# Graph attention and experts on one core: nodes without edges taken first by the expert stage

## The diff under test

Nodes get a rank: those without edges first, then the others. VectorE works the ranks out at the start of layer 1 with two matmuls for counts; GpSimd scatters (node, position) pairs into a DRAM table `by_rank`, ten columns of 128 in each of layer 1's groups 0 to 7. Layer 2 reads the table back, and during its last groups gathers, normalises and transposes group 0 of the expert stage, whose constants it loads too. The expert stage takes nodes by rank: groups below 8 add the bias in place of a gathered layer-2 row; x is gathered and the output scattered by GpSimd. Position loads of a tail before layer 1 are gone, and the first two groups' position gathers come behind group 2's rows.

```diff
@@ layer 1, GpSimd
+            def place(at, rows):
+                pool.indirect_dma_start(d["by_rank"], bass.IndirectOffsetOnAxis(ap=at, axis=0), rows, None).then_inc(s["placed"], 16)
...
-            positions_in(0, 0)
-            positions_in(1, 1)
-            positions(0, 0)
             def body(g, w, nxt, chain):
-                if nxt:
+                first = isinstance(g, int) and g == 0
+                if nxt and not first:
                     positions(g + 1, 1 - w)
                 if chain:
                     rows_in(g + 2, w)
                     logits_in(g + 2, w)
+                    if first:
+                        positions_in(0, 0)
                     deviations(g + 2, 0)
-                    positions_in(g + 2, w)
+                    if first:
+                        positions_in(1, 1)
+                    else:
+                        positions_in(g + 2, w)
                     deviations(g + 2, 1)
                 if isinstance(g, int) and g == 0:
                     ...
                     ins.then_inc(w2_lo, 1)
+                    ...
+                    positions(0, 0)
+                    positions(1, 1)
+                    ...
+                    positions_in(2, 0)
+                    for t in range(PLACED):
+                        place(rank[:, t:t + 1], node[:, t, :])
+                if not isinstance(g, int):
+                    carried_wait(pool, passed_p, s["placed"], 16 * PLACED * g)
+                    pool.tensor_copy(at_rank, rank[:, bass.ds(PLACED * g, PLACED)])
+                    pool.tensor_copy(at_node, node[:, bass.ds(PLACED * g, PLACED), :]).then_inc(node_made, 1)
+                    carried_wait(pool, passed_p, node_made, g + 2)
+                    for j in range(PLACED):
+                        place(at_rank[:, j:j + 1], at_node[:, j, :])
+                if isinstance(g, int) and g == EG - 3:
+                    for t in range(PLACED * g, HB):
+                        place(rank[:, t:t + 1], node[:, t, :])
@@ layer 2, GpSimd, group EG - 3; ScalarE, VectorE and TensorE follow with token_normalise, token_moments, token_turn
+                    pool.wait_ge(f["table_in"][0], 16)
+                    pool.wait_ge(turned, 6 * (EG - 1))
+                    for t in range(TG):
+                        pool.indirect_dma_start(f["x1"][0][:, t, :], None, a["x"],
+                                                bass.IndirectOffsetOnAxis(ap=f["table"][:, t, 0:1], axis=0)).then_inc(f["x_in"][0][t], 16)
@@ layer 2, sync engine
+                if isinstance(g, int) and g == EG - 3:
+                    sp.wait_ge(s["placed"], 16 * HB)
+                    table_load(0, 0, 2 * TG, 0)
+                    ...
                 for t in range(TG):
                     sp.wait_ge(row_out, 8 * g + 2 * t + 2)
                     sp.dma_start(d["layer2"][bass.ds(g * GE + t * P, P), :], rows[:, t % 2, :]).then_inc(st[t % 2], 16)
+                if isinstance(g, int) and g == 0:
+                    sp.wait_ge(f["consts"], 1)
+                    sp.dma_start(f["graw"][:], a["L0_ffn_gate_w"].rearrange("(k p) e -> p k e", p=P)).then_inc(f["small_in"], 16)
+                    ...
@@ expert stage, GpSimd (the sync engine's loads of x and stores of out are gone)
+                def tile_in(t):
+                    if not first:
+                        carried_wait(pool, passed_p, row_out, 8 * G - 16 + 2 * t + 2)
+                    pool.indirect_dma_start(x1[W][:, t, :], None, a["x"],
+                                            bass.IndirectOffsetOnAxis(ap=stage[:, W, t, 0:1], axis=0)).then_inc(x_in[W][t], 16)
+                    if not alone:
+                        carried_wait(pool, passed_p, turned, 8 * G - 8 + 2 * t + 2)
                         pool.indirect_dma_start(raw[:, t, :], None, d["layer2"], ...)
+                def tile_sum(t):
+                    ...
+                    pool.tensor_tensor(x1[W][:, t, :], x1[W][:, t, :], bias[:] if alone else raw[:, t, :], ALU.add).then_inc(added, 1)
+                for t in range(3):
+                    tile_in(t)
+                for t in range(2):
+                    tile_sum(t)
+                tile_in(3)
+                deviations(pool, f, 2 * G, 0)
+                for t in (2, 3):
+                    tile_sum(t)
+                if not first:
+                    for t in range(TG):
+                        row_store(W, t)
+                deviations(pool, f, 2 * G + 1, 1)
@@ expert stage, VectorE
-            moments(1, 1, 0)
             def body(g, w, first, last):
                 best_two(g)
                 combine(g)
+                if first:
+                    moments(1, 1, 0)
                 if not last:
                     moments(g + 1, 1 - w, 1)
```

More of the change, by code:

```diff
@@ L1246, in _ @@
             keep_busy(4)
+            pe.wait_ge(order, 2)
+            pe.matmul(AS[:, 0:HB], g1[:].rearrange("p a j -> p (a j)")[:, 0:P],
+                      g1[:].rearrange("p a j -> p (a j)")[:, P + HB:P + 2 * HB], start=True, stop=True)
+            pe.matmul(AS[:, P:P + HB], ones, g1[:].rearrange("p a j -> p (a j)")[:, P + HB:P + 2 * HB], start=True,
+                      stop=True).then_inc(counted, 1)
             logits(0, 0)
@@ L1277, in _, with experts_shared, deviations, gat_layer_2 @@
             tail(EG - 1, 5)
-def gat_layer_2(nc, a, d, s):
+ISOLATED = 8
+assert ISOLATED % 2 == 0 and ISOLATED * GE <= N - E and NG * TG == HB
+def experts_shared(nc, ctx, s):
+    k = Kit(nc, ctx, "f_")
+    f = {}
+    f["xt"] = k.sb("xt", [P, 2, 2, KC, GE], F32R)
+    f["x1"] = [s["raw"][:, 0:TG, 0:D], None]
+    f["res"] = s["raw"][:, TG:2 * TG, 0:D]
+    f["raw"] = s["wraw"][:, 0:TG, :]
+    f["bias"] = k.sb("bias", [P, D])
+    f["table"] = k.sb("table", [P, HB, 2], I32)
+    f["stats"] = k.sb("stats", [P, 2, 2, 2, 6])
+    f["mv"] = k.sb("mv", [P, 2, 2, 2])
+    f["rstd"] = k.sb("rstd", [P, 2, 2])
+    f["nmr"] = k.sb("nmr", [P, 2, 2])
+    f["ln_const"] = k.sb("ln_const", [P, 6])
+    f["b1"] = k.sb("b1", [P, FC])
+    f["graw"] = k.sb("graw", [P, KC, EXPERTS])
+    f["gate"] = k.sb("gate", [P, KC, 2, EXPERTS], F32R)
+    f["b2raw"] = s["wraw"][0:96, TG, :]
+    f["spread_f"] = s["wraw"][0:96, TG + 1, 0:P]
+    f["spread_w"] = k.sb("spread_w", [96, P], F32R)
+    f["cpad"] = k.sb("cpad", [P, TG, 96])
+    f["iota_i"] = k.sb("iota_i", [P, EXPERTS], I32)
+    f["iota_f"] = k.sb("iota_f", [P, EXPERTS])
+    f["T"] = [k.ps("p_t0"), k.ps("p_t1")]
+    f["x_in"] = [k.sems(f"s_x{w}_", TG) for w in range(2)]
+    f["table_in"] = k.sems("s_table", 2)
+    for n in ("added", "stat", "mvr", "vv", "pw", "ln", "normed", "turned", "hi_out", "lo_out", "small_in", "consts", "passed"):
+        f[n] = k.sem("s_" + n)
+    return f
+def deviations(pool, f, r, u):
+    rstd, nmr, mv, ln_const = f["rstd"], f["nmr"], f["mv"], f["ln_const"]
+    pool.wait_ge(f["mvr"], r + 1)
+    pool.tensor_tensor(rstd[:, u, :], mv[:, u, :, 1], ln_const[:, 2:4], ALU.add)
+    pool.tensor_tensor(nmr[:, u, :], mv[:, u, :, 0], ln_const[:, 4:6], ALU.mult).then_inc(f["vv"], 1)
+    pool.wait_ge(f["vv"], r + 1)
+    pool.tensor_tensor(rstd[:, u, :], rstd[:, u, :], ln_const[:, 0:2], ALU.pow).then_inc(f["pw"], 1)
+    pool.wait_ge(f["pw"], r + 1)
+    pool.tensor_tensor(nmr[:, u, :], nmr[:, u, :], rstd[:, u, :], ALU.mult).then_inc(f["ln"], 1)
+def gat_layer_2(nc, a, d, s, f):
     with ExitStack() as ctx:
         k = Kit(nc, ctx, "b_")
-        xt = k.sb("xt", [P, 2, 2, KC, GE], F32R)
+        xt = f["xt"]
         raw = s["raw"].rearrange("p (w j) c -> p w j c", w=2)
@@ L1548, in body @@
                     unit_rows(g, w, u)
+                    if isinstance(g, int) and g == EG - 2 and u in (2, 5):
+                        if u == 2:
+                            expert_constants()
+                        token_moments(u // 3)
+                    if isinstance(g, int) and g == EG - 1:
+                        token_low(u)
                     if chain:
@@ L1599, in unit, with token_turn @@
                 mm.then_inc(unit_done, 1)
+            def token_turn(h):
+                pe.wait_ge(f["normed"], h // 2 + 1)
+                pe.wait_ge(agg_done, 6 * EG)
+                wait(pe, f["lo_out"], h - 1)
+                for kk in range(3):
+                    mm = pe.transpose(T[h % 2][:, kk * P:(kk + 1) * P],
+                                      f["raw"][:, h // 2, (3 * (h % 2) + kk) * P:(3 * (h % 2) + kk + 1) * P], s["ident"][:])
+                mm.then_inc(f["turned"], 1)
             def keep_busy(n):
@@ L1621, in body @@
                     unit(g, w, u)
+                    if isinstance(g, int) and g == EG - 1:
+                        token_turn(u)
                     if nxt and u < KC:
@@ L1629, in _, with moe_ffn @@
             groups(pe, body)
-def moe_ffn(nc, a, d, s, out):
+def moe_ffn(nc, a, d, s, f, out):
     with ExitStack() as ctx:
[L1637 to L1641, removed]
-        hid = k.sb("hid", [P, FC, GE])
```

(77 more changed lines are left out.)

229 lines of the change are left out of this document (144 added, 85 removed).

## What the kernel has to compute

```python
def _L0_gnn_ref(x, edge_index, W1, a_src1, a_dst1, b1, W2, a_src2, a_dst2, b2):
    h = gat_layer(x, W1, a_src1, a_dst1, b1, src, dst, heads=8, out_c=96, concat=True)
    h = jax.nn.elu(h)
    return gat_layer(h, W2, a_src2, a_dst2, b2, src, dst, heads=1, out_c=768, concat=False)
def _L0_ffn_ref(x, gate_w, w1, b1, w2, b2):      # 8 experts of 48 hidden units, best 2 of a token
    ...
    h = jax.nn.gelu(jnp.einsum('nd,edh->enh', xf, w1) + b1, approximate=False)
    y = jnp.einsum('enh,ehd->end', h, w2) + b2
    out = jnp.einsum('ne,end->nd', combine, y)
x = x + _L0_gnn_ref(_layernorm(x), edge_index, ...)
x = x + _L0_ffn_ref(_layernorm(x)[None], ...)[0]
```

## Baseline

| | us |
|---|---|
| median of three runs (1733.2 to 1747.13) | 1735.14 |
| the profiled execution | 1740.68 |
| its span | 1739.0 |
| TensorE busy in the span | 1599.8 (92%) |
| VectorE busy | 1080.7 (62%) |
| GpSimd busy | 708.1 (41%) |
| ScalarE busy | 645.4 (37%) |

### Profiler output for the unedited kernel

One profiled execution on the slowest core, in us unless ns is written; L12 is line 12 of the kernel. 1 busy time (PEld: TensorE's weight loads), 2 busy tenths in 40 slices (PEclk: granted clock), 3 DMA queues, 4 the chain that ended last, 5 costly groups with the idle time before them and its releaser, 6 DMA issues. The chain is left out here.

```text
span 1739.0 us, 26100 instructions
## 1 busy us (share of the span) xinstructions
PE 1599.8 (92%) x8545; PEld 1315.1 (76%) x8545; DVE 1080.7 (62%) x2311; ACT 645.4 (37%) x1113; POOL 708.1 (41%) x810
## 2 busy tenths in 40 slices
PE   7788679999999997799999958999999999999999
PEld 4443447777777896789999956888888887888788
DVE  5575548777777653566766525566656566665664
ACT  5444235555455541242232204234323432343332
POOL 7324378656566203261321024443443344334430
PEclk9889779999999997899999988999999999999999
DMA  9623012222222513232232142533453344335431
GB/s 284 168 66 93 22 43 75 74 74 73 70 77 72 94 49 100 64 106 100 87 127 82 55 148 72 181 112 118 146 170 109 118 157 159 109 118 165 153 109 64
DMA packets 100019, 185.21 MB, mean 107 GB/s; under 512 B 28112, under 2 KB 59138, under 8 KB 99828
## 3 DMA queue, kind: packets, MB, share of 16 engines
q1 hardware_dynamic: 78836, 105.47, 18.4%
q0 software_dynamic: 21120, 78.93, 15.9%
HBM read 121.54 MB, written 62.81 MB: 106 GB/s over the span
## 5 line engine op out<-in xcount | busy, mean ns | idle before, releaser
L2050 PE MATMUL f_p_row<-w1s,f_hs 128*128 128x384 f32 x1422 | 285.5, 340 | 0.1
L1181 PE MATMUL a_p_h<-a_xt,w1s 128*128 128x512 f32 (+1 forms) x1080 | 275.2, 406 | 0.0
L1596 PE MATMUL b_p_row<-w2s,b_xt 128*128 128x384 f32 x1440 | 274.9, 346 | 0.0
L2034 PE MATMUL f_p_h<-f_xt,w1s 128*128 128x512 f32 (+1 forms) x1080 | 263.5, 395 | 0.0
L1596 PEld LDWEIGHTS b_p_row<-w2s,b_xt 128*128 128x128 f32 x1440 | 256.0, 193 | 6.9 <-issue 6.4
L2050 PEld LDWEIGHTS f_p_row<-w1s,f_hs 128*128 128x128 f32 x1422 | 251.0, 188 | 0.4 <-DVE f_hs L1939 0.4
L1181 PEld LDWEIGHTS a_p_h<-a_xt,w1s 128*128 128x128 f32 x1080 | 204.4, 197 | 39.0 <-issue 2.0
L2034 PEld LDWEIGHTS f_p_h<-f_xt,w1s 128*128 128x128 f32 x1080 | 199.6, 188 | 43.8
L1756 POOL DMA_INDIRECT wraw<-layer,f_stage x80 | 86.3, 1078 | 223.6 <-PE f_p_t L1996 221.0
L1881 DVE TENSOR_TENSOR f_xt<-f_p_t,f_xt 128x384 fp32r<-128x384 f32 x158 | 87.3, 553 | 112.6 <-ACT f_xt L1794 112.3
L1768 POOL TENSOR_TENSOR f_x<-f_x,wraw 128x768 f32<-128x768 f32 x76 | 139.0, 1839 | 24.8 <-DMA f_x<-in_x_dram 24.3
(11 more groups left out here) (313 smaller groups left out, 2643.6 us busy)
## 6 DMA issues: line engine op xcount, KB each, us to landing
f_x<-in_x_dram SPq DMA_DIRECT2D x80, 384.0 KB, 5.5
out_dram<-f_res SPq DMA_DIRECT2D x79, 384.0 KB, 6.0
layer<-b_rows SPq DMA_DIRECT2D x40, 384.0 KB, 2.3
layer<-a_rows SPq DMA_DIRECT2D x50, 256.0 KB, 3.1
layer<-a_rows SPq DMA_DIRECT2D x10, 260.0 KB, 3.1
o_key<-in_dst_dram SPq DMA_DIRECT2D x1, 2500.0 KB, 17.1
o_both<-in_L_gnn_W_dram SPq DMA_DIRECT2D x6, 384.0 KB, 6.5
wraw<-in_L_gnn_W_dram SPq DMA_DIRECT2D x8, 288.0 KB, 33.5
```

The costliest lines, as they stand in the source:

```text
L1181: mm = pe.matmul(out, lhs(x), rhs(y), start=start and i == 0, stop=stop and i == 2, skip_group_check=True)
L1596: mm = pe.matmul(ROW[u % 4][:, 0:HALF], xt[:, w, x, kk, t * P:(t + 1) * P], w2s[:, y, kk, h * HALF:(h + 1) * HALF], start=kk == 0 and i == ...
L2034: mm = pe.matmul(H[(w + m) % 2][:, 0:n], s["f1"][:, x, kk, m * P:(m + 1) * P], xt[:, w, y, kk, 0:n], start=kk == 0 and i == 0, stop=kk == ...
L2050: mm = pe.matmul(ROW[u % 3][:, 0:HALF], hs[:, x, m, t * P:(t + 1) * P], s["f2"][:, y, m, cols], start=False, stop=m == FC - 1 and i == 2, ...
```

## Measured

Run time went up by 1.9%.

| | before | after |
|---|---|---|
| median, us | 1735.82 (1733.2 to 1747.13) | 1771.93 (1766.81 to 1775.44) |
| the profiled execution | 1740.68 | 1775.44 |
| its span | 1739.0 | 1773.7 |
| GpSimd busy in the span | 708.1 (41%) | 911.3 (51%) |

Four runs of each. The change makes the kernel slower: ratio 1.0187, 95% interval 1.0154 to 1.0221. That is 36 us, and the predicted range ended at 1768.

A forecast was written before the change was run, and what follows sets the result against it. The prediction took TensorE as the limit in the expert stage, with changes in the handover, GpSimd's serial work in layer 1 and layer 2's load waits. It summed -26 + 6 + 17 + 8, about +5 us, to 1740 us, range 1712 to 1768.

The forecast's parts named there:

- Handover, 26 us saved: Between layer 2 and the expert stage: of 34.2 us, about 26 saved; router 4.1 and about 1 of start stay, transposes move.
- First expert group, 6 us: Start of the expert stage: gives back about 6 us, as group 1's moments come behind its routing, ScalarE's first Gelu behind them.
- Layer 1, 17 us: Layer 1's loop: plus 17 us, about 7 by group 3 and about 10 over seven later groups, from scatters on GpSimd.
- The first term: Layer 1, group 3: about 7 us later, because ten scatters (12.5 us) stand ahead of its gather on GpSimd.
- the wait for group 2's rows: Layer 1: VectorE's 17.15 us wait, behind sixteen position gathers on GpSimd, was to go.
- The second term: Layer 1's later groups: scatters of 13 to 15 us against 10.2 spare, 1 to 4 us a group, about 10 over seven.
- Layer 2, 8 us: Layer 2: the queue storing rows and loading masks waits for expert constants made behind the first group's weight split, about 8 us.
- The last scatter, put as even: End of the kernel: the last scatter, with saved loads before layer 1 and the table load, was to come out even.
- A steady expert group, no cost: Expert stage: TensorE is the limit and nothing in a steady group asks for less TensorE work; no term in the sum.
- All four terms of the sum: Whole kernel: -26 us between layer 2 and the expert stage, +6 first expert group, +17 layer 1, +8 layer 2.

## Looking back

### Why the prediction was wrong

The time was put at 1740 us, range 1712 to 1768, as -26 for the handover from layer 2 to the expert stage, +6 for the first expert group, +17 for layer 1 and +8 for layer 2. It is 1771.93, against 1735.82 before.

**The main cause** is GpSimd. The change gives it 80 scatters in layer 1 and every output store, and it works its list in order. The ten scatters of a group stand ahead of the gather of the next rows, and VectorE waits for those rows. With the table written by the sync engine in seven pieces instead (in node order), layer 1's loop took 408.8 us, with the scatters 429.4, before 406.7: 20.6 us are the scatters'. With each scatter replaced by a fill of about its length on GpSimd, which writes nothing to DRAM, 18 of the 25 us lost by the ninth group were lost again. So these 18 are time in the list and not the writes; the other 7 go with the scatters' somewhat longer blocks, and what lengthens them was not tested. Two more causes, shown by taking them away, are a drain of GpSimd at the end (10.3 us) and the blocked store and mask queue in layer 2 (10 to 12 us). With all three away the kernel took 1735.1 us, the kernel of before beside it 1740.84, ratio 0.9968 (0.9925 to 1.0011). Against the three stand the handover, 28.9 us saved, and the expert groups, which took back 16 us of it.

**Handover, 26 us saved: held.** From ScalarE's last decay copy of layer 2 to its copy of the first router's logits it went from 91.8 to 62.9 us, 28.9 saved. Of the 2.9 beyond the forecast 1.2 are in the router, which was to stay at 4.1 us and took 2.9: its granted clock was 0.68 before, behind 30 us in which TensorE was busy for 6, and 1.00 after, right behind layer 2's products.

**First expert group, 6 us: held.** From the first router to the second it took 8.3 us longer. As forecast, the moments of the next group now stand ahead of the first Gelu, and TensorE waited 6.20 us for that Gelu, where it had not waited before. The forecast left out what follows: in that wait TensorE's granted clock fell from 0.99 to 0.50, the lower level of 1.2 GHz, and the nine products behind it took 4.04 us instead of 2.32. The two make 7.9 of the 8.3 us.

**Layer 1, 17 us: mechanism right, size wrong.** The forecast had 7 us by group 3, because ten scatters stand ahead of its gather, and 10 over the groups behind. Measured from VectorE's first softmax reciprocal, the loop was 11.2 us behind where it waited for group 3's rows, then lost 13.6 more over six groups (2.3 a group) and regained 2.1 in the last: 22.7.

The first term failed. Of its 11.2 us the scatters are 10.0; with the table stored in pieces the loop was 1.2 us behind there. Counted from that reciprocal the gather of group 3's rows starts 13.4 us later than before (301.48 us with the reciprocal at 213.12, before 286.14 with it at 211.23). The forecast let VectorE absorb 5.5 of the scatters' 12.5 us and gave no row for that, and VectorE had no such lead: before the change it already waited for these same rows (start us, us, instruction, idle before it).

```profile
293.74 1.02 DVE L1057 BATCH_NORM_STATS2 a_stats<-raw 128x6 f32<-128x384 f32 x2 [2.59 <-DMA raw<-in_x_dram,a_stage]
```

Nor was the wait for group 2's rows (17.15 us) gone, as the forecast said. The sixteen position gathers that caused it had only moved, and with no scatter at all VectorE still waited 15.61 us for group 3's rows; with the scatters it waited 24.44 us.

The second term came near by luck. Its own figures, 13 to 15 us of scatters against 10.2 us to spare, give 2.8 to 4.8 us a group and 20 to 34 over seven, not the 1 to 4 and 10 that were written. Ten scatters with their copies took 16.3 to 16.8 us in a steady group, and GpSimd had waited 10 to 12 us there before. A group lost only 2.3 us of that excess of about 5, as the rest of GpSimd's list became shorter too: 29.5 us a group (46.1 less the scatters), before 32.6 (43.9 less the wait). Why it did no run shows.

Beside the loop, the way to layer 2 took 2.8 us longer. The scatters are not its cause, as it is as long with the table stored in pieces (72.9 and 73.0 us); ScalarE there waits 6.47 us for row stores, which it did not before, and no run tested that. The 1.9 us at the start are within the 208.7 to 215.7 us that seven kernels with the same code took up to the first reciprocal.

**Layer 2, 8 us: held.** The sync engine's queue, which stores rows and loads masks, stood 18.8 us until the expert constants were made, and the interval between two of layer 2's decay copies that holds this wait went from 32.7 to 44.7 us; with the loads of the constants moved to a later group it was 33.0. Moved behind that group's row stores the handover took 5 us longer; ahead of them, in the kernel with all three causes away, it did not, and layer 2 gained 10.6 us. The first of these two placements alone took 1772.22 us, so its gain in the layer did not reach the time: in its trace 5 us went in the handover and 5 between layer 1's first reciprocal and layer 2, where that edit touches nothing. The forecast had named the queue and what it waits for.

**The last scatter, put as even: failed, 10.2 us.** Before, the sync engine stored the last rows, and 2.8 us after the end of VectorE's last residual the kernel ended. Now it takes 13.0. The scatter itself is cheap, 0.96 us on GpSimd and 3 us to landing. But GpSimd drains when a stage closes, and this drain now follows the last scatter, with no other engine at work:

```
GpSimd's DRAIN at the end of the expert stage, from the trace's records: start us, length us, end of the kernel us
before                                    1692.95   6.72   1738.96
after                                     1764.29   9.21   1773.72
after, last rows by the sync engine       1743.47   8.96   1766.22
```

The drain was there before as well, but it began 46 us ahead of the end, where it cost nothing. With only the last group's rows given back to the sync engine the kernel ended 2.7 us after the last residual; its median was 1766.89 us.

**A steady expert group, no cost: failed, 7.3 us over 17 groups.** It asks for no more TensorE work, as the forecast said, but its side work is now close enough to TensorE to delay it. The groups by line show TensorE's product of the routing's weights waiting 5.3 us in all, before 0.0. First the line of after, then of before (busy time, mean ns, idle before it and what ended it):

```profile
L2194 PE MATMUL g_p_r<-ident,f_cpad 128*96 128x128 f32 x80 | 12.7, 281 | 5.3 <-DVE f_cpad L2108 5.2
```

```profile
L2021 PE MATMUL f_p_r<-ident,f_cpad 128*96 128x128 f32 x80 | 12.0, 272 | 0.0
```

What makes VectorE late there is visible in one of the steady groups. Timelines of after: VectorE's, then GpSimd's over the same time; then VectorE's of before for the same two instructions, while GpSimd sums nothing.

```profile
1428.18 1.75 DVE L2100 TENSOR_SCALAR g_wgt<-g_gap 128x4 f32<-128x4 f32 x1
...
1430.31 1.82 DVE L2103 TENSOR_TENSOR g_comb<-g_onehot 128x32 f32<-128x32 f32 x1
```

```profile
1428.06 1.85 POOL L1936 TENSOR_TENSOR g_x<-g_x,wraw 128x768 f32<-128x768 f32 x1
1430.24 1.84 POOL L1936 TENSOR_TENSOR g_x<-g_x,wraw 128x768 f32<-128x768 f32 x1 [0.32 <-DMA wraw<-layer,g_stage]
```

```profile
1410.63 0.17 DVE L1920 TENSOR_SCALAR f_wgt<-f_gap 128x4 f32<-128x4 f32 x1
...
1411.16 0.19 DVE L1923 TENSOR_TENSOR f_comb<-f_onehot 128x32 f32<-128x32 f32 x1
```

Two instructions of 0.17 and 0.19 us take 1.75 and 1.82, and each ends within 0.05 us of the GpSimd sum that started just before it. The Trainium skill, SBUF — State Buffer, section "SBUF: two separate sides", says that VectorE and GpSimd take a shared pair of ports as an exclusive lock, held for a whole instruction, so that the other blocks until it is over; VectorE needs the pair in a two-port mode or, against a GpSimd instruction that reads SBUF, with two inputs in SBUF. The trace agrees, 0.19 us becoming 1.82. It is not so in every group: over the 17 groups these two lines took 9.3 and 10.9 us, before 2.9 and 3.3. Two lines earlier in the routing, lengthened already before the change, took 20.9 us together, before 36.2. The wait at this product is read from the trace alone: no run moved the sums, so their part in it is argued, and the other 2 us of the 7.3 are not placed.

Put together, the six differences from the forecast are +10.4 in layer 1 with the start and the way to layer 2, +10.2 at the end, +7.9 in the expert groups behind the first, +2.3 in the first, +1.8 in layer 2 and -2.9 in the handover, 29.7 us: a forecast of +5 and a measured +34.7 between the two profiled spans. All four terms of the sum had the right sign. The last scatter and the expert groups, put at nothing, make 18 us of the gap, and layer 1 makes 10.

### What to carry to other kernels

Write out the in-order list of the engine that issues the gathers for one group, with every gather, scatter and copy at its measured length, and hold it against the group's time: a wait is removed only if its cause leaves the list, and work that fills the gap and more costs time in every group (here 2.3 us, for an excess of about 5). Look at what closes each stage. A store moved to GpSimd at the very end brings its drain onto the path, and the last rows are best left to another queue. In a shared in-order queue, a wait for late data belongs behind every load that others need soon.

### What the runs showed of the hardware

- GpSimd's drain at a stage's end took 6.6 to 15.7 us in the seven other stage ends that I read in the traces of before and after (168 to 1693 us), and 9.21 us, all on the path, where the last instruction was a scatter.
- A plain store of 10,240 pairs of 8 bytes took 32.1 us to land (80 KB), and ScalarE waited 10.88 us for the row stores behind it. In pieces of 1,280 pairs each took 7.9 us, and in the loop nothing waited.
- Ten indirect scatters of 128 pairs took GpSimd 12.5 us when they came undisturbed, one each 1.28 us, and 14.3 us in a steady group, where two of the ten took 2.09 and 1.75 us instead of 0.96. What lengthened those two I did not test.
- Behind a wait of 6.20 us, in which TensorE's granted clock fell from 0.99 to 0.50, nine products took 4.04 us instead of 2.32.
